# Batch 0's output projection placed in the head of batch 1's attention, its residual on ScalarE and GpSimd

## What was changed

The projection of batch 0 leaves the q/k/v phase. It is cut into 32 units of two products and issued between the row scores of the first slots of batch 1's attention, one or two units after each half, three a slot. It writes into banks that the transposed scores and the weighing use only later. ScalarE copies the results out of PSUM (slots 3, 6, 8 and 11) into parts of `pr` that are not yet in use, GpSimd multiplies by the gate and adds to `x`, and VectorE takes the statistics at the end of the phase. The first transposed score waits for all eight copies. In the norm phase the projection stays where it is, and its residual goes the same way: copy on ScalarE, multiply and add on GpSimd, statistics on VectorE one tile later.

```diff
@@ class Projection @@
-            def __init__(self, l, b, mem, y, ps):
-                self.l, self.b, self.mem, self.y, self.ps = l, b, mem, y, ps
-
-            def project(self, pe, i):
-                if i == 0:
+            def __init__(self, l, b, mem, y, ps, free):
+                self.l, self.b, self.mem, self.y, self.ps, self.free = l, b, mem, y, ps, free
+
+            def product(self, pe, n):
+
+                i, p = n // (H // 2), n % (H // 2)
+                if n == 0:
                     pe.wait_ge(proj_loaded.sem, proj_loaded.at(16 * 34))
-                    pe.wait_ge(normalised.sem, normalised.at(0))
-                if i > 1:
-                    pe.wait_ge(gated.sem, gated.at(2 * i - 2))
-                for p in range(H // 2):
-                    for qh in range(2):
-                        r = 64 * qh
-                        mm = pe.matmul(self.ps[2 * (i % 2) + qh][:, 0:C], self.mem.oT[r:r + 64, p, i * P:i * P + P],
-                                       self.mem.wp[r:r + 64, p, :], start=p == 0, stop=p == H // 2 - 1)
-                mm.then_inc(mm_done.sem, 2)
-
-            def residual(self, dve, i):
+                if i > 1 and p == 0:
+                    pe.wait_ge(proj_copied.sem, proj_copied.at(self.free[i]))
                 for qh in range(2):
-                    n = 2 * i + qh
-                    tile = TB * self.b + TB // 2 * qh + i
-                    dve.wait_ge(mm_done.sem, mm_done.at(2 * i + 2))
-                    dve.tensor_tensor(self.y[:, qh, :], self.ps[2 * (i % 2) + qh][:, 0:C],
-                                      gate_b[:, self.l, 0, self.b, :], ALU.mult).then_inc(gated.sem, 1)
-                    dve.wait_ge(gated.sem, gated.at(n + 1))
-                    dve.tensor_tensor(x[:, tile, :], x[:, tile, :], self.y[:, qh, :], ALU.add).then_inc(added.sem, 1)
-                    dve.wait_ge(added.sem, added.at(n + 1))
-                    dve.bn_stats(stats[:, tile, :], x[:, tile, :]).then_inc(stats_taken.sem, 1)
-
-            def passed(self):
-                for s in (mm_done, gated, added, stats_taken):
+                    r = 64 * qh
+                    mm = pe.matmul(self.ps[i][qh][:, 0:C], self.mem.oT[r:r + 64, p, i * P:i * P + P],
+                                   self.mem.wp[r:r + 64, p, :], start=p == 0, stop=p == H // 2 - 1)
+                if p == H // 2 - 1:
+                    mm.then_inc(mm_done.sem, 2)
+
+            def copy(self, act, i):
+                act.wait_ge(mm_done.sem, mm_done.at(2 * i + 2))
+                for qh in range(2):
+                    act.activation(self.y(2 * i + qh), self.ps[i][qh][:, 0:C], ACT.Copy).then_inc(proj_copied.sem, 1)
+
+            def tile(self, n):
+                return TB * self.b + TB // 2 * (n % 2) + n // 2
+
+            def add(self, pool, n):
+                pool.wait_ge(proj_copied.sem, proj_copied.at(n + 1))
+                pool.tensor_tensor(self.y(n), self.y(n), gate_b[:, self.l, 0, self.b, :], ALU.mult).then_inc(gated.sem, 1)
+                pool.wait_ge(gated.sem, gated.at(n + 1))
+                pool.tensor_tensor(x[:, self.tile(n), :], x[:, self.tile(n), :], self.y(n), ALU.add).then_inc(added.sem, 1)
+
+            def stats(self, dve, n):
+                dve.wait_ge(added.sem, added.at(n + 1))
+                dve.bn_stats(stats[:, self.tile(n), :], x[:, self.tile(n), :]).then_inc(stats_taken.sem, 1)
+
+            def moved(self):
+                for s in (mm_done, gated, added, proj_copied, stats_taken):
...
@@ qkv_phase @@
-                if b > 0:
-                    proj = Projection(l, b - 1, mem, mem.w2r[:, H // 2:H // 2 + 2, :],
-                                      [ps[:, qh, :] for ps in qkv_ps for qh in range(2)])
...
-                        elif b > 0:
-                            pe.wait_ge(gated.sem, gated.at(TB - 2 + 2 * t))
...
                         if b > 0:
                             mem.spread_last(pe, tp_ps[0][:, :])
-                            for i in range(TB // 2):
-                                proj.project(pe, i)
...
-                        if b > 0:
-                            for i in range(TB // 2):
-                                proj.residual(dve, i)
...
@@ attention_phase @@
+                if b > 0:
+                    proj = Projection(l, b - 1, mem, lambda n: pr[:, 1 + n // 4, n % 4, 0:C],
+                                      [(col_ps[1], col_ps[2]), (o_ps, col_ps[0]), (col_ps[1], col_ps[2]), (o_ps, col_ps[1])], (0, 0, 2, 5))
+                    UNITS = TB // 2 * PAIRS
+                    COPY_AT = {3: 0, 6: 1, 8: 2, 11: 3}
+
+                def project(pe, s, half):
+
+                    n = 2 * s + half
+                    for u in range(3 * n // 2, min(UNITS, 3 * (n + 1) // 2)):
+                        proj.product(pe, u)
...
+                    if b > 0 and c == 0 and e == 0:
+                        pe.wait_ge(proj_copied.sem, proj_copied.at(TB))
...
                             if s < ROWS:
                                 rows(pe, s, 0, 0)
+                            if b > 0:
+                                project(pe, s, 0)
...
                             if s < ROWS:
                                 rows(pe, s, 1, 1)
+                            if b > 0:
+                                project(pe, s, 1)
...
@@ attention_phase, ScalarE, VectorE, GpSimd @@
+                            if b > 0 and s in COPY_AT:
+                                proj.copy(act, COPY_AT[s])
+                            if b > 0 and 1 <= c <= 2:
+                                act.wait_ge(added.sem, added.at(4 * c))
...
                         for p in range(PAIRS - 3, PAIRS - 1):
                             invert(dve, p)
+                            if b > 0:
+                                for n in range(4 * (p - PAIRS + 3), 4 * (p - PAIRS + 3) + 4):
+                                    proj.stats(dve, n)
...
+                        if b > 0:
+                            for n in range(4):
+                                proj.add(pool, n)
                         for p in range(PAIRS):
                             max_parts(p)
+                            if b > 0 and p == 0:
+                                for n in range(4, TB):
+                                    proj.add(pool, n)
...
@@ mlp_phases, the norm phase @@
-                    proj = Projection(l, B - 1, mem, sb(f"y{l}", [P, 2, C], ctx=ctx2),
-                                      [bank(f"pp{l}{k}", ctx2) for k in range(4)])
+                    yp = sb(f"yp{l}", [P, TB, C], ctx=ctx2)
+                    pp = [bank(f"pp{l}{k}", ctx2) for k in range(4)]
+                    proj = Projection(l, B - 1, mem, lambda n: yp[:, n, :],
+                                      [(pp[0], pp[1]), (pp[2], pp[3])] * 2, (0, 0, 2, 4))
...
+                            for n in range(TB):
+                                proj.add(pool, n)
...
                                 if 2 <= t < 2 + TB // 2:
-                                    proj.project(pe, t - 2)
+                                    for p in range(H // 2):
+                                        proj.product(pe, H // 2 * (t - 2) + p)
...
                                     modulate(act, t, b, t % 2)
+                                    if 2 <= t < 2 + TB // 2:
+                                        proj.copy(act, t - 2)
...
-                                if 2 <= t < 2 + TB // 2:
-                                    proj.residual(dve, t - 2)
+                                if 3 <= t < 3 + TB // 2:
+                                    proj.stats(dve, 2 * (t - 3))
+                                    proj.stats(dve, 2 * (t - 3) + 1)
```

More of the change, by code:

```diff
@@ L163, in build @@
         row_taken = signal("row_taken")
+        proj_copied = signal("proj_copied")
         u_step = signal("u_step")
@@ L1195, in _ @@
                                     split(dve, t + 2, t % 2)
-                if b > 0:
-                    proj.passed()
                 if b == 0:
@@ L1414, in _ @@
                         spread(PAIRS - 2)
+                if b > 0:
+                    proj.moved()
                 rowscores.passed(2 * ROWS)
@@ L1488, in _ @@
                                 if t == 1:
-                                    mem.spread_last(pe, proj.ps[3][:, :])
+                                    mem.spread_last(pe, pp[3][:, :])
+                                if t == 2:
+                                    pe.wait_ge(normalised.sem, normalised.at(0))
                                 if 2 <= t < 2 + TB // 2:
-                                    proj.project(pe, t - 2)
+                                    for p in range(H // 2):
+                                        proj.product(pe, H // 2 * (t - 2) + p)
                         @block.scalar
@@ L1504, in _ @@
                             normalise(dve, 1, 1, 1)
-                            mem.normalise_last(dve, proj.ps[3][:, :])
```

(1 more changed line is left out.)

## The program it belongs to

```python
sh_msa, sc_msa, g_msa, sh_mlp, sc_mlp, g_mlp = jnp.split(mod, 6, axis=-1)
h = _modulate(_ln(x), sh_msa, sc_msa)
qkv = (h @ w_qkv + b_qkv).reshape(B, N, 3, nh, hd).transpose(2, 0, 3, 1, 4)
q, k, v = (qkv[0], qkv[1], qkv[2])
attn = jax.nn.softmax(jnp.einsum('bhqd,bhkd->bhqk', q, k) * hd ** (-0.5), axis=-1)
o = jnp.einsum('bhqk,bhkd->bhqd', attn, v).transpose(0, 2, 1, 3).reshape(B, N, C)
x = x + g_msa[:, None, :] * (o @ w_proj + b_proj)
xn = _modulate(_ln(x), sh_mlp, sc_mlp)
# the MLP, or the experts, on xn
```

## Baseline

| | |
|---|---|
| time, median of 3 runs | 2989.82 us (2989.19 to 2990.05) |
| profiled execution: time, span | 2988.46 us, 2986.7 us |
| PE busy | 2585.2 us (87%) |
| DVE busy | 2004.6 us (67%) |
| ACT busy | 1299.7 us (44%) |
| POOL busy | 304.8 us (10%) |
| mean granted TensorE clock | 0.893 of full speed |

### Profiler output for the unedited kernel

The page is one execution under the profiler, slowest core; times in us unless marked ns, Lnnn a source line. Parts: engine busy times, 40 slices in busy tenths (PEclk is TensorE's granted clock), DMA queues, the critical chain, the costliest instruction groups (busy, mean ns, idle before and its releaser), DMA issues. The chain is left out here.

```text
span 2986.7 us, 50862 instructions
## 1 busy us (share of the span) xinstructions
PE 2585.2 (87%) x18996; PEld 1734.0 (58%) x18996; DVE 2004.6 (67%) x3845; ACT 1299.7 (44%) x2646; POOL 304.8 (10%) x740
## 2 busy tenths in 40 slices
PE   6889779988986988998898498989896898799788
PEld 3468553364335956336433398989895334533388
DVE  1567669847957556985895655454657894799564
ACT  1000138845872123884587221111114585478521
POOL 0555400010000000001000000000001000100000
PEclk9678789997997988999798699999998799889889
DMA  4200000000010000000001011010000000000100
GB/s 146 52 1 1 4 6 9 14 8 1 14 38 18 0 23 4 9 17 5 1 14 38 18 40 40 0 40 0 1 11 16 2 17 13 1 6 17 48 1 32
DMA packets 46449, 54.40 MB, mean 18 GB/s; under 512 B 22057, under 2 KB 36539, under 8 KB 45968
## 3 DMA queue, kind: packets, MB, share of 16 engines
q1 hardware_dynamic: 46258, 51.83, 6.2%
HBM read 47.93 MB, written 2.70 MB: 17 GB/s over the span
## 5 line engine op out<-in xcount | busy, mean ns | idle before, releaser
L1351 DVE TENSOR_REDUCE mx<-row_ps 128x2 f32<-128x1024 f32 x768 | 918.3, 1220 | 77.1 <-PE row_ps L1254 72.6
L1332 ACT ACTIVATE pr<-cps 128x512 f32<-128x512 f32 x1536 | 824.8, 600 | 159.4 <-PE cps L1273 136.9
L1254 PE MATMUL row_ps<-ks,qs 54*128 54x512 f32 x1536 | 469.7, 495 | 51.7 <-DVE mx L1351 46.1
L1273 PE MATMUL cps<-qs,ks 56*128 56x512 f32 x1536 | 504.1, 487 | 6.4 <-ACT pr L1332 2.9
L1287 PE MATMUL o_ps<-pr,val 128*32 128x256 f32 (+1 forms) x5760 | 481.3, 409 | 0.0
L1273 PEld LDWEIGHTS cps<-qs,ks 56*128 56x128 f32 x1536 | 211.3, 190 | 336.6 <-ACT pr L1332 269.8
L1558 ACT ACTIVATE oT<-up 128x512 f32<-128x512 f32 (+1 forms) x240 | 133.1, 555 | 557.7 <-PE up L849 550.8
L847 PE MATMUL up<-hh,w1h 128*128 (+1 forms) x864 | 250.6, 290 | 66.4 <-DVE w L773 66.4
L1254 PEld LDWEIGHTS row_ps<-ks,qs 54*128 54x128 f32 x1536 | 192.5, 206 | 127.1 <-DVE mx L1351 118.7
L1287 PEld LDWEIGHTS o_ps<-pr,val 128*32 128x32 f32 x5760 | 116.1, 108 | 243.2 <-issue 152.0
L1581 PE MATMUL dn<-w2h,gh 128*128 128x288 f32 x864 | 255.4, 296 | 0.0
(11 more groups left out here) (263 smaller groups left out, 3596.6 us busy)
## 6 DMA issues: line engine op xcount, KB each, us to landing
inv_b<-inv_d SPq DMA_DIRECT2D x168, 64.0 KB, 2.0
w2r<-in_fc_w SPq DMA_DIRECT2D x6, 1296.0 KB
w1r<-in_fc_w SPq DMA_DIRECT2D x12, 576.0 KB
wa<-in_ada_w SPq DMA_DIRECT2D x6, 864.0 KB
wv<-in_rot_W SPq DMA_DIRECT2D x3, 1536.0 KB
sums<-o_sb SPq DMA_DIRECT2D x168, 2.0 KB, 1.8
wqr<-in_qkv_w SPq DMA_DIRECT2D x6, 432.0 KB
w1r<-in_fc_w SPq DMA_DIRECT2D x18, 144.0 KB
```

The source lines that it names most:

```text
L1254: mm = pe.matmul(row_ps[half][:, h, :], qs[r:r + KD, p, t * P:t * P + P], ks[r:r + KD, p, half * 512:half * 512 + 512], start=True, stop=True)
L1273: pe.matmul(col_ps[n % 3][:, :], ks[r:r + KA, p, kt * P:kt * P + P], qs[r:r + KA, p, qh * 512:qh * 512 + 512], start=True, stop=True).then ...
L1332: act.activation(pr[:, c % 3, e, :], col_ps[n % 3][:, :], ACT.Exp).then_inc(col_free.sem, 1)
L1351: dve.tensor_reduce(mx[:, p % 2, :, t, half], row_ps[half][:, :, :], AX_X, ALU.max).then_inc(rowmax.sem, 1)
```

## A guess before measuring

VectorE was taken to bound the attention head, and the projection to pace the norm phase. Terms of -16.6, +2, +2, +1.3, -1.5 and +0.5 gave -12.3 us per layer, -37 in all, shaded to -34: 2956 us, range 2942 to 2972.

## Measured

Faster: a run takes 1.2% less time than it did.

The kernel after the change took 2954.89 us (median of 4 runs, 2951.46 to 2957.53) against 2989.94 us before (2989.19 to 2994.39): 35.05 us less, ratio 0.9879, 95% interval 0.9862 to 0.9896. The prediction was 2956 us, range 2942 to 2972. The profiled execution took 2951.46 us, its span is 2949.7 us against 2986.7, and its mean granted clock 0.904 against 0.893. The four times go with the clock: 0.904 in the two of 2951.46 and 2953.07 us, 0.900 in the two slower ones.

What follows compares the result with a forecast made beforehand.

Steps and rivals of the forecast that it cites:

- The main cause: Batch 1's q/k/v phase: without the projection, the first q/k/v product starts near 626.6 us, removing 16.6 us per layer.
- starting at the low clock: Batch 1's q/k/v phase: its first two tiles would now meet TensorE's low clock, +2 us per layer.
- The moved work: Attention head: projection units under the row scores make slots of 2.4 to 2.5 us, +2 us over eleven slots.
- The mis-sized term: Attention head, TensorE per slot: three units 1.4 us plus two row-score pairs 0.9 us, 2.3 us against VectorE's 2.27.
- The way to slower that the forecast feared: Attention head: TensorE stays at the low clock, slots 3.9 us, +18 us per layer against -15, about 2999 us; slower 0.04.
- The wait for the last copies: Attention of batch 1: score 0 waits for the last two copies, +1.3 us per layer.
- The clock step: End of the attention head: busier TensorE leaves at full clock instead of 0.50, first scores faster, -1.5 us per layer.
- the prediction's three terms for it: Batch 1's attention, per layer: longer head slots +2 us, waiting for the last two copies +1.3, faster first scores -1.5.
- The norm phase: Norm phase: projection sets the pace; copy, multiply and add in series may lengthen its end, +0.5 us per layer.
- The forecast's last 3 us: Whole kernel: the three-layer sum of -37 us was shaded to -34 for semaphore latencies.

## Looking back

### Why the prediction was right in its sum, and which of its steps missed

**The main cause, as forecast.** Batch 0's projection had TensorE to itself for 17.73 us at the start of batch 1's q/k/v phase, while the split of its input that the first q/k/v product needs was done 0.95 us after the projection began. Without the projection that product starts at 626.50 instead of 643.21 us, and the phase is 15.35, 15.34 and 14.50 us shorter in the three layers. The prediction had 16.6 us less 2 us for starting at the low clock, 14.6 us. That is 45 us of gain; the attention and norm phases gave back some 11 of them, some 3 more came in stages that the change doesn't touch (in the profiled executions), and the medians differ by 35.05 us.

**The moved work is free, which the forecast only half believed.** In the head of the attention, the first 11 slots, TensorE computes one tile's row scores a slot and VectorE takes their maxima. The forecast charged 2 us per layer for it, as TensorE would need 2.3 us a slot against VectorE's 2.27. It was 0: sixteen reductions take 18.19 us before and after, and with seven eighths of the projection left out of the head the kernel still took 2951.04 us, with the attention stage no shorter. The mis-sized term is TensorE's time a slot. The two row pairs, put at 0.9 us, hand over to the next product after 0.34 and 0.41 us, 0.75 together, and two of the three pieces of projection that a slot carries take 0.79, so three are an estimated 1.2 us and not 1.4; behind the half slot with one piece the next weight loads still wait 0.5 us for a maximum. That VectorE paces the head was right: with the residual's gate and add put on VectorE there, the kernel took 2975.99 us and the three stages were 20.6 us longer, most of the gain gone. The way to slower that the forecast feared, the low clock in the head with slots of 3.9 us, did not come about: the granted clock was 1.00 there.

**The wait for the last copies came as forecast.** It was put at 1.3 us. TensorE stands idle for 0.91 us ahead of the first transposed score, and that score comes 1.36 us later in its stage than before, in each layer.

**The clock step had the wrong sign.** The forecast was that a busier TensorE would leave the head at the full clock and save 1.5 us in the first scores. The head did run at a granted clock of 1.00 (2.4 GHz) instead of 0.50 (1.2 GHz), and the two slots behind it, where only row and transposed scores are issued, took 0.75 us less. But in those slots, with the projection over, the clock fell to 0.50, and it stayed there for the first 8 us of the weighing, where TensorE sets the pace. Half a slot takes 2.16 us there and 1.24 us at the full clock. From the first weighing to its end the stage grew by 2.09, 1.84 and 2.97 us, so the step cost 1.5 us net where 1.5 had been forecast as a saving. The whole stage grew by 2.69, 2.46 and 3.57 us; the prediction's three terms for it (+2, +1.3, -1.5) came to +1.8. With eight throw-away products per layer in those two slots the clock stayed at 1.00, the stage took 190.9 us instead of 193.4, and the kernel 2945.3 us. The Trainium skill, "TensorE: Matmul & The Clock Gate", Part 1, says that the gate passes half or all of the pulses by how busy the array has been of late; the trace agrees as to the two levels (0.50 and 1.00).

**The norm phase cost more than forecast.** Moving its residual to ScalarE and GpSimd was put at +0.5 us, since the projection itself sets the pace of those steps. The pace is unchanged (steps 4.56 us apart), but from the last step's start to the statistics' aggregation it now takes 10.55 us instead of 9.32 in each layer: +1.23 us. Two things can be behind it: copy, multiply and add follow one another on two engines, and the operations with which VectorE splits a tile into a high and a low part for the MLP slow down beside GpSimd's multiplies and adds, a cast from 0.22 to 0.81 us and a subtraction from 0.42 to 1.04. With the norm phase alone put back as it was, the casts took 0.22 us, that stretch took 9.31 or 9.32 us again, and the kernel took 2950.07 us. How the 1.23 us divides wasn't tested; in the last step, where it counts, the trace has GpSimd's last add over at 904.97 us and VectorE in its slowed subtractions until 905.55, so there the slowed operations end last. The rest of that phase's differences between the two kernels (+2.92, -0.05 and -0.45 us in all) goes with how long TensorE ran at the low clock in three places: the transposes and the product ahead of the last pair's division, the first quarter of the projection (5.33 to 6.83 us in either kernel), and in the second layer the expert gate's products at the end. The Trainium skill, "SBUF — State Buffer", section "Who interferes with whom", says that GpSimd and VectorE share a pair of ports that one of them holds for a whole instruction, that casts and operations with two inputs in SBUF on VectorE can meet it, and that a `tensor_reduce` doesn't. The traces agree: a slowed cast ends at 890.51 us, where GpSimd's next operation starts, and the reductions of the head keep their 18.19 us beside 7.14 us of GpSimd work.

**The sum.** The prediction had -14.6, +1.8 and +0.5 us per layer, -12.3; the trace has means of -15.1, +2.9 and +0.8, -11.4. The total came out close in part by luck: a q/k/v phase slightly better than forecast and a free head happened to make up for the clock and the norm phase. The forecast's last 3 us, from -37 to -34 for semaphore latencies, rested on no row, and the 3 us between the two profiled spans that lie in stages the change doesn't touch have nothing to do with its terms.

### What to carry to other kernels

Look for a stretch that one engine works alone, and for another stretch that a different engine paces: the same products cost 17.7 us in the first and, but for 1.4 us until the last results were copied, nothing in the second, provided that their results leave by engines idle there. When such a stretch is filled, look also at the seam behind it, since the granted clock may fall in the next lull and be missing where TensorE sets the pace. Giving work to GpSimd beside casts and two-input operations of VectorE can cost more than it frees when VectorE wasn't the bound.

### What the runs showed of the hardware that was not expected

- TensorE's clock fell without a long idle time: in the 4 us from 699.02, before it fell at about 705, TensorE was busy for 3.09 us (18 matmul records) and idle for at most 0.91 us at a time. The run with the throw-away products has the same 3.09 us there (21 records) and 3.99 against 3.91 us in the next 4 us (23 records against 15), and its clock stayed full.
- More TensorE work made the kernel faster: eight useless products in each of the three layers took 2.5 us per layer off the attention stage.
- GpSimd's 128x288 multiply or add takes 0.80 us where VectorE's takes 0.45, and a VectorE cast of 0.22 us beside it takes 0.81.
